# A fused attention and expert layer on eight cores: its query blocks in the order 0, 3, 2, 1, and each stage behind a head at a shorter distance

## The chip, the cores and the metric

The kernel runs on the eight cores of one Trainium2 chip. The cores form two dies of four. Each core works on one of eight independent sequences and runs the same program, so nothing is exchanged between cores. The metric is the time on the device, in microseconds, of the slowest core.

## The reference, cut to what matters

One sequence has 512 tokens of 128 channels. There are 16 heads of 8 channels. Each head has two causal softmax maps over the same queries; their weighted difference is normalised by the sum of its absolute values. A layer of 8 experts and one shared expert follows.

```
x = x + layernorm(attention(layernorm(x)))
x = x + layernorm(experts(layernorm(x)))

# attention
s1 = q @ k1.T * scale;  s2 = q @ k2.T * scale      # causal, per head
attn = softmax(s1) - sigmoid(lambda) * softmax(s2)
attn = attn / max(sum(abs(attn)), 1e-6)
out = (attn @ v) @ Wo.T

# experts
scores = softmax(x @ gate.T);  comb = the two highest scores, the others 0
y = sum over e of comb[:, e] * ((silu(x @ w1[e]) * (x @ w3[e])) @ w2[e])
y = y + (silu(x @ sw1) * (x @ sw3)) @ sw2
```

## The kernel before, in words

**Blocks and ticks.** The 512 queries are cut into four blocks of 128. Because attention is causal, block 0 attends to 128 keys, block 1 to 256, block 2 to 384 and block 3 to 512. One head of one block is a tick: t = 16 * block + head gives 64 ticks (HEADS), and further ticks behind them flush what is left. Every engine runs a loop over the same ticks, and its program is in the order of that loop; each engine executes its own instructions strictly in that order. Semaphores join the engines.

**A head.** TensorE makes the two score maps of a head into one of three banks S (L928, and L931 adds the causal mask; in block 0 L922). VectorE takes the row maximum (L701), ScalarE the exponential with its row sum (L548). This is done up to two ticks ahead where the ring of three banks allows. Then the stages behind a head follow, and each has a lag in ticks. At LAG_C = 2 the coefficient of the second map is worked out: GpSimd does it for blocks 1 to 3 (L489, L490), VectorE for block 0. At LAG_X = 3 the two maps are combined, on VectorE (L821), or on GpSimd for every second head of more than 256 keys (L498, L500). At LAG_XT = 5 TensorE transposes the combined map (L1005), and one tick later ScalarE copies it out (L579) and sums absolute values for heads of more than 256 keys (L585). For shorter heads VectorE makes that sum, one instruction for two heads (L849). At LAG_V = 7 TensorE multiplies four heads with the values (L1029). Heads of 128 and 256 keys are transposed and copied in pairs.

**Behind a block.** `last_values` is the tick in which the last values of a block are made. The times of a block's tail are counted from it: HOPS for TensorE, STEPS for VectorE, STD_ATT and STD_X1 for GpSimd. The tail is a chain: copy of the output (L570), transposes (L944), division (L728), output projection (L953), layernorm, residual, layernorm, transpose to n2T (L958, copied by L766), gate logits (L962), and nine small routing steps on VectorE. From `FFN_START` on, the experts of this block follow as 13 items. An item is two chunks of 128 hidden channels (L985 on TensorE, tanh on ScalarE L564, two products on VectorE L808 and L841). One item is put into a tick while heads run, none between the last head and the last values, and two in a tick after that. The down projections (L1051) go in three batches for blocks 0 to 2, each evacuated by VectorE (L865) and added up by GpSimd (L513, L514), and in nine for the last block. In block 0, in the ticks 1 to LAG_XT - 1, TensorE also runs two filler products of zeros per tick (L992).

**Where the items lie.** Before the change, block 0's items are in ticks 32 to 44, block 1's in 48 to 60, the first three of block 2 in 61 to 63, and the other ten, with the 13 of block 3, behind the last head. All of block 1's heads run with no item beside them. Down batches are written (block, batch): (0,0) is in tick 37, (0,1) in 44, (0,2) in 49, (1,0) in 53, (1,1) in 59 and (1,2) in 63.

The order of loads is not tied to ticks: SyncE stores the split projections and loads the stacks of queries and keys in four groups of four heads, each for all 512 tokens (L386, L393), then the rest of the weights.

## Time and profile before

| | |
|---|---|
| time, median of 3 runs | 215.8 us (215.6 to 218.67) |
| time of the profiled execution | 215.42 us |
| its span, slowest core (core 1) | 214.0 us |
| spans of the eight cores | 203.5 to 214.0 us |
| TensorE busy | 180.9 us, 85% |
| VectorE busy | 159.7 us, 75% |
| ScalarE busy | 133.2 us, 62% |
| GpSimd busy | 102.9 us, 48% |

The span is from the first to the last instruction of a core; 1.4 us of the profiled execution lie around it. The page shows the slowest core. A share of busy time is an average over stretches with different limits: the heads of block 0, the heads of blocks 1 to 3, and the flush behind the last head, which is nearly all TensorE. Stretches are named by the first exponential of a block. On core 0 these are at 16.0, 38.1, 61.4 and 104.0 us, and the last exponential ends at about 153.9 us.

### The profile page before, as it was taken

What the parts mean: (1) busy time and instruction counts of PE and PEld (TensorE: products, weight loads), DVE (VectorE), ACT (ScalarE), POOL (GpSimd) and SP (SyncE); (2) the same over time, 40 slices, a digit from 0 to 9 for tenths busy, and PEclk for the clock granted to TensorE, in tenths of its full rate; (3) what the DMA queues carried; (4) which work ended last, traced back from release to release, by engine and by line L of the source; (5) the groups of instructions that cost most, each with busy time, mean ns of one, the idle gap of its engine ahead of it and who ended that gap; (6) DMA issues with size and microseconds to landing.
All of it is one profiled execution on the core that took longest, in us unless ns stands there. A gap on an engine that the chain in (4) does not pass through costs nothing.

```text
span 214.0 us, 5436 instructions; the slowest of 8 cores (203.5 to 214.0 us)
## 1 busy us (share of the span) xinstructions
PE 180.9 (85%) x1400; PEld 141.1 (66%) x1400; DVE 159.7 (75%) x447; ACT 133.2 (62%) x444; POOL 102.9 (48%) x199
## 2 busy tenths in 40 slices
PE   6799977755589799899899698997986899999980
PEld 2354544433368488678487586686875799999980
DVE  2456999981877988789889989799985177587552
ACT  4158799783447665999998779997982222222200
POOL 6307005850484567657888878578862013212001
PEclk9979996585856969999999999999998898888886
DMA  3726679999100000000000000000000000000000
GB/s 111 259 79 170 147 169 197 294 206 217 23 0 0 3 2 0 6 0 3 2 2 3 0 14 6 0 3 0 3 3 12 3 0 3 0 2 2 15 0 12
DMA packets 8349, 10.54 MB, mean 49 GB/s; under 512 B 864, under 2 KB 7328, under 8 KB 8320
## 3 DMA queue, kind: packets, MB, share of 16 engines
q1 hardware_dynamic: 7904, 10.07, 18.7%
q8 instruction: 12, 0.20, 0.4%
q10 hardware_dynamic: 416, 0.14, 0.2%
q14 instruction: 17, 0.14, 0.2%
HBM read 8.76 MB, written 1.44 MB: 48 GB/s over the span
## 4 chain that ended last, share of the span: by engine, by line
PE 41%; issue 15%; DVE 10%; POOL 10%; SPq 9%; DMA 7%; ACT 4%; POOLq 1%; DVEq 1%; ACTq 0%
PE H L985 11%; PE S L985 6%; DMA k_stack<-k_parts 6%; SPq L393 5%; PE OB L1029 4%; PE OB L1051 4%; PE S L928 3%; PE XB L1005 3%; POOL rz L489 3%; PE S L1051 3%; DVE nm L701 2%; PE YB L1051 2%; ACT ex L548 2%; DMA xin<-x 2%; POOL yacc L513 2%
## 5 line engine op out<-in xcount | busy, mean ns | idle before, releaser
L548 ACT ACTIVATE ex<-S,nm 128x128 f32<-128x128 f32 (+3 forms) x128 | 67.5, 555 | 15.9 <-DVE nm L701 15.8
L701 DVE TENSOR_REDUCE nm<-S 128x1 f32<-128x384 f32 (+3 forms) x88 | 54.7, 634 | 11.3 <-PE S L931 11.1
L928 PE MATMUL S<-k_stack,q_stack 72*128 72x256 bf16 (+2 forms) x96 | 31.3, 363 | 15.8 <-ACT ex L548 8.7
L489 POOL TENSOR_TENSOR rz<-Z,minus_one 128x1 f32<-128x1 f32 x48 | 28.1, 585 | 23.0 <-ACT ex L548 22.7
L985 PE MATMUL H<-n2T,w1s 128*128 128x128 f32 x160 | 28.4, 304 | 3.1 <-DVE gact L841 2.6
L548 ACT ACTIVATION_READ_ACCUMULATOR ex<-S,nm 128x1 f32 x128 | 29.7, 232 | 0.0
L579 ACT COPY xT<-XB 128x512 f32<-128x512 f32 (+2 forms) x45 | 24.0, 534 | 7.8 <-PE XB L1005 7.7
L564 ACT ACTIVATE th<-H 128x256 f32<-128x256 f32 x40 | 15.9, 397 | 20.0 <-PE H L985 19.9
L985 PEld LDWEIGHTS H<-n2T,w1s 128*128 128x128 f32 x160 | 23.2, 209 | 6.5 <-issue 4.6
L1005 PE MATMUL XB<-ident,ex 128*128 128x128 f32 x148 | 26.4, 297 | 1.0 <-DVE ex L821 0.7
L928 PEld LDWEIGHTS S<-k_stack,q_stack 72*128 72x128 bf16 x96 | 9.6, 107 | 26.5 <-issue 25.4
L821 DVE SCALAR_TENSOR_TENSOR ex<-ex,negc 128x128 f32<-128x128 f32 (+3 forms) x49 | 25.7, 537 | 1.0 <-POOL negc L490 0.4
L985 PE MATMUL H<-n2T,w3s 128*128 128x128 f32 x160 | 26.3, 291 | 0.0
L931 PE MATMUL S<-maskb,identb 128*128 128x128 bf16 (+2 forms) x88 | 23.4, 265 | 0.0
L985 PEld LDWEIGHTS H<-n2T,w3s 128*128 128x128 f32 x160 | 23.1, 208 | 0.0
L490 POOL TENSOR_SCALAR negc<-Z,rz,nlam 128x1 f32<-128x1 f32 x48 | 18.8, 392 | 8.8 <-POOL rz L489 8.8
L1005 PEld LDWEIGHTS XB<-ident,ex 128*128 128x128 f32 x148 | 19.6, 155 | 2.9 <-issue 2.0
L808 DVE SCALAR_TENSOR_TENSOR act<-th,H 128x256 f32<-128x256 f32 x40 | 16.3, 411 | 3.6 <-ACT th L564 3.5
L585 ACT ACTIVATE ex<-ex 128x384 f32<-128x384 f32 (+1 forms) x30 | 18.4, 614 | 0.0
L500 POOL TENSOR_TENSOR ex<-scaled,ex 128x384 f32<-128x384 f32 (+1 forms) x15 | 17.0, 1133 | 2.2
L841 DVE TENSOR_TENSOR gact<-act,H 128x256 f32<-128x256 f32 x40 | 16.1, 414 | 1.4 <-DVE act L808 0.7
L1029 PE MATMUL OB<-xT,vpad 128*32 128x128 f32 x320 | 16.4, 311 | 0.0
(151 smaller groups left out, 299.3 us busy)
## 6 DMA issues: line engine op xcount, KB each, us to landing
k_stack<-k_parts SPq DMA_DIRECT2D x24, 96.0 KB
w1s<-w SPq DMA_DIRECT2D x1, 1408.0 KB, 9.4
w3s<-w SPq DMA_DIRECT2D x1, 1408.0 KB, 10.6
q_stack<-q_parts SPq DMA_DIRECT2D x4, 288.0 KB
w2s<-w_full SPq DMA_DIRECT2D x1, 1024.0 KB, 12.5
k_parts<-parts SPq DMA_DIRECT2D x6, 128.0 KB, 2.3
q_parts<-parts SPq DMA_DIRECT2D x3, 128.0 KB, 2.3
w2s<-w_rest SPq DMA_DIRECT2D x1, 384.0 KB, 14.5
```

The lines of the kernel that those rows point to most:

```text
L489: then_wait(gp.tensor_tensor(rz[:, i:i + 1], Z[:, zb, 1, h:h + 1], minus_one[:, :], ALU.pow))
L490: gp.tensor_scalar(negc[:, i:i + 1], Z[:, zb, 0, h:h + 1], rz[:, i:i + 1], nlam[:, h:h + 1], ALU.mult, ALU.mult).then_inc(negc_ready, 1)
L548: ins = nc.scalar.activation(ex[:, u % EXR, m, 0:N], S[f % RING][:, c * N:(c + 1) * N], ACT.Exp, bias=nm[:, u % NMR, m:m + 1], scale=1.0, ...
L579: nc.scalar.copy(xT[:, grp % 2, u % G:u % G + w, 0:N], xt_banks[xt_bank[unit_of[u]]][:, 0:w * N].rearrange("p (w n) -> p w n", n=N)).then_ ...
L701: v.tensor_reduce(dst, src, AX.X, ALU.max, negate=True).then_inc(nm_ready, 1)
L821: v.scalar_tensor_tensor(out=ex[:, buf, 0, 0:N], in0=ex[:, buf, 1, 0:N], scalar=negc[:, u % 4:u % 4 + 1], in1=ex[:, buf, 0, 0:N], op0=ALU. ...
L928: mm(sbank[:, c * N:(c + 1) * N], stacks[0][:, h, j * P:(j + 1) * P], stacks[1 + m][:, h, 0:N], start=(c == 0), stop=False, skip_group_che ...
L931: mm(diagonal, identb[:, :], maskb[:, 0:w, :], start=False, stop=True, skip_group_check=True).then_inc(s_full, 1)
L985: last = mm(hb[:, col:col + P], ws[:, ITEM * i + c, :], n2T[:, b, :], start=True, stop=True)
L1005: last = tr(xt_banks[xt_bank[k]][:, col:col + P], ex[:, u % EXR, 0, c * P:(c + 1) * P], ident[:, :])
L1029: last = mm(OB[QUAD * i:QUAD * (i + 1), g * P:(g + 1) * P], vpad[:, c, G * g + i, :], xT[:, grp % 2, i, c * P:(c + 1) * P], start=(c == 0) ...
L1051: last = mm(products[:, i * D:(i + 1) * D], gact[0:rows, ch, :], w2s[0:rows, ch, :], start=(c == 0), stop=(c == len(groups[e]) - 1))
```

## The change

The blocks of queries are taken in the order 0, 3, 2, 1: the heads of ticks 16 to 31 have 512 keys, those of 32 to 47 have 384, and those of 48 to 63 have 256. In what follows a slot is a group of 16 ticks; before, slot and block were the same. Rows of the input and output and the number of key chunks follow `ORDER`. The lags go from 2, 3, 5, 7 to 1, 2, 3, 5. All slots use the shorter table of a block's tail, so the experts begin 7 ticks behind a block's last values and not 10 in the first two slots. The filler products of L992 depend on LAG_XT and are now in the ticks 1 and 2 only.

As these numbers fall out, the items of the four slots lie in ticks 27 to 39, 43 to 55, 59 to 63 with eight more behind the heads, and the last 13 behind them. The down batches (0,0) to (1,2) are in ticks 32, 41, 45, 48, 57 and 61, and (2,0) is put into tick 69, right behind the last values.

```diff
@@ -39,6 +39,9 @@
...
+    ORDER = (0, 3, 2, 1)
@@ -86,7 +89,7 @@
...
-    LAG_C, LAG_X, LAG_XT, LAG_V = 2, 3, 5, 7
+    LAG_C, LAG_X, LAG_XT, LAG_V = 1, 2, 3, 5
@@ -103,8 +106,8 @@
...
-    HOPS = [HOPS_FIRST] * (NJ - 2) + [HOPS_NEXT, HOPS_LAST]
-    STEPS = [STEPS_FIRST] * (NJ - 2) + [STEPS_NEXT, STEPS_LAST]
+    HOPS = [HOPS_NEXT] * (NJ - 1) + [HOPS_LAST]
+    STEPS = [STEPS_NEXT] * (NJ - 1) + [STEPS_LAST]
@@ -112,11 +115,11 @@
...
-    FFN_START = (10, 10, 7, 7)
-    STD_ATT = (6, 6, 5, 5)
-    STD_X1 = (8, 8, 6, 6)
+    FFN_START = (7, 7, 7, 7)
+    STD_ATT = (5, 5, 5, 5)
+    STD_X1 = (6, 6, 6, 6)
     OSB = (1, 1, 1, 1)
-    GATE_EXP = (11, 11, 8, 8)
+    GATE_EXP = (8, 8, 8, 8)
     STD_OUT = 5
...
-    NO_DOWN = [NO_DOWN_FIRST] * (NJ - 2) + [(0, 1, 2, 3, 4, 6, 7, 8)] * 2
+    NO_DOWN = [(0, 1, 2, 3, 4, 6, 7, 8)] * NJ
...
     def span(t):
 
-        return P * (t // H + 1)
+        return P * (ORDER[min(t // H, NJ - 1)] + 1)
...
-                sp.dma_start(out[b * P:(b + 1) * P, :], yacc[:, b, :]).then_inc(out_stored, 16)
+                sp.dma_start(out[ORDER[b] * P:(ORDER[b] + 1) * P, :], yacc[:, b, :]).then_inc(out_stored, 16)
...
-                        mark["x1"] = note(v.tensor_tensor(x1[:, b, :], aon[:, :], xin[:, b, :], ALU.add))
+                        mark["x1"] = note(v.tensor_tensor(x1[:, b, :], aon[:, :], xin[:, ORDER[b], :], ALU.add))
...
-                            h, j = u % H, u // H
+                            h, j = u % H, ORDER[u // H]
...
-                        for c in range(u // H + 1):
+                        for c in range(ORDER[u // H] + 1):
...
-                j, g = grp // NG, grp % NG
+                slot, g = grp // NG, grp % NG
+                j = ORDER[slot]
...
-                    if g == 0 and j:
-                        pe.wait_ge(o_evac, j)
+                    if g == 0 and slot:
+                        pe.wait_ge(o_evac, slot)
```

TensorE, behind the last heads. `XB` and `S` are banks that take transposed maps, `OB` takes the values, `YB` the transposed output. Before:

```order
L1029 MATMUL OB<-xT,vpad 32x128 x16
L1005 MATMUL XB<-ident,ex 128x128 x4
L1005 MATMUL S<-ident,ex 128x128 x4
L1029 MATMUL OB<-xT,vpad 32x128 x16
L944 MATMUL YB<-ident,osb 128x128 x4
L985 MATMUL S<-n2T,w1s 128x128 x2
```

The same place in the changed kernel, whose line numbers are a little higher:

```order
L1035 MATMUL OB<-xT,vpad 32x128 x8
L1010 MATMUL XB<-ident,ex 128x128 x4
L1035 MATMUL OB<-xT,vpad 32x128 x8
L949 MATMUL YB<-ident,osb 128x128 x4
L1057 MATMUL OB<-w2s,gact 128x128 x8
L990 MATMUL S<-n2T,w1s 128x128 x2
```

The last values are 8 products and no longer 16, one pair of transposed heads goes ahead of them, and a down batch now stands right behind the transposed output.

TensorE, where the last slot's `n2T` is made in the flush. Before:

```order
L985 MATMUL S<-n2T,w1s 128x128 x2
L985 MATMUL S<-n2T,w3s 128x128 x2
L958 MATMUL YB<-ident,n 128x128
L1051 MATMUL S<-w2s,gact 128x128 x9
L985 MATMUL H<-n2T,w1s 128x128 x2
```

In the changed kernel:

```order
L990 MATMUL H<-n2T,w1s 128x128 x2
L990 MATMUL H<-n2T,w3s 128x128 x2
L1057 MATMUL S<-w2s,gact 128x128 x9
L963 MATMUL YB<-ident,n 128x128
L990 MATMUL S<-n2T,w1s 128x128 x2
```

The down batch stood between the transpose and the first item that needs its copy; now it stands ahead of both.

VectorE, in the last slot. Before, heads of 512 keys (`nm` is the maximum, `ex` the combination, `act` and `gact` the products of an item):

```order
L701 TENSOR_REDUCE nm<-S 128x1 x2
L629 TENSOR_SCALAR n<-x,mv_x,rstd_x 128x128
L808 SCALAR_TENSOR_TENSOR act<-th,H 128x256
L841 TENSOR_TENSOR gact<-act,H 128x256
L865 TENSOR_TENSOR yexp<-YB,comb 128x384
```

In the changed kernel, heads of 256 keys:

```order
L706 TENSOR_REDUCE nm<-S 128x2
L813 SCALAR_TENSOR_TENSOR act<-th,H 128x256
L826 SCALAR_TENSOR_TENSOR ex<-ex,negc 128x256
L722 SCALAR_TENSOR_TENSOR den<-Z,sab 128x16
L846 TENSOR_TENSOR gact<-act,H 128x256
L854 TENSOR_REDUCE sab<-ex 128x2
```

One maximum instruction serves both maps of a head, but VectorE combines every head and sums its absolute values, which ScalarE and GpSimd share in the longer heads.

## Rows read from the trace of the kernel before

The windows give for each stretch (us from the span's start) its length, then TensorE, its weight loads, VectorE, ScalarE and GpSimd, then the granted clock, the DMA share and GB/s. In timelines a row has start, length, engine, line, operation, output and inputs, count.

**Rows 1.** Windows of core 0: stretch, length, then busy us and (instructions) as below
```profile
16.00:38.10 22.10, 20.62 (x66) 10.08 (x65) 13.32 (x49) 13.53 (x70) 1.07 (x5) 0.54 0.85 198
38.10:61.40 23.30, 19.06 (x130) 12.23 (x127) 20.94 (x52) 19.12 (x74) 14.77 (x31) 0.65 0.51 123
61.40:104.00 42.60, 38.12 (x344) 30.00 (x337) 36.94 (x100) 33.76 (x114) 27.51 (x53) 0.95 0.01 2
104.00:153.90 49.90, 45.36 (x433) 36.57 (x431) 45.04 (x111) 44.75 (x135) 39.54 (x67) 1.00 0.01 3
153.90:213.80 59.90, 49.96 (x397) 46.98 (x395) 35.14 (x111) 15.68 (x41) 11.70 (x26) 0.81 0.02 5
```

**Rows 2.** Timeline of VectorE, core 0, block 1: start us, us, engine, line, operation
```profile
43.90 0.68 DVE L701 TENSOR_REDUCE nm<-S 128x2 f32<-128x512 f32 x1
44.50 0.47 DVE L821 SCALAR_TENSOR_TENSOR ex<-ex,negc 128x256 f32<-128x256 f32 x1
44.89 0.68 DVE L849 TENSOR_REDUCE sab<-ex 128x2 f32<-128x512 f32 x1
45.48 0.68 DVE L701 TENSOR_REDUCE nm<-S 128x2 f32<-128x512 f32 x1
```

**Rows 3.** Timeline of ScalarE, core 0, block 3, heads of 512 keys
```profile
140.58 0.71 ACT L548 ACTIVATE ex<-S,nm 128x512 f32<-128x512 f32 x1
...
141.24 0.41 ACT L564 ACTIVATE th<-H 128x256 f32<-128x256 f32 x1
141.50 0.62 ACT L579 COPY xT<-XB 128x512 f32<-128x512 f32 x1
141.97 0.69 ACT L585 ACTIVATE ex<-ex 128x512 f32<-128x512 f32 x1
```

**Rows 4.** Timeline of ScalarE, core 0, block 2, heads of 384 keys
```profile
88.56 0.53 ACT L579 COPY xT<-XB 128x384 f32<-128x384 f32 x1
88.92 0.59 ACT L585 ACTIVATE ex<-ex 128x384 f32<-128x384 f32 x1
...
89.44 0.64 ACT L548 ACTIVATE ex<-S,nm 128x384 f32<-128x384 f32 x1
```

**Rows 5.** Timeline of VectorE, core 0, behind the last head
```profile
176.74 0.72 DVE L841 TENSOR_TENSOR gact<-act,S 128x256 f32<-128x256 f32 x2
177.37 0.55 DVE L865 TENSOR_TENSOR yexp<-OB,comb 128x384 f32<-128x384 f32 x1
...
181.40 0.29 DVE L766 COPY n2T<-YB 128x128 f32<-128x128 f32 x1 [0.70 <-PE YB L958]
```

**Rows 6.** Timeline of TensorE, core 0, block 0
```profile
23.53 1.91 PE L992 MATMUL XB<-zeros 128*128 128x512 bf16 x4
...
27.77 0.63 PE L1005 MATMUL XB<-ident,ex 128*128 128x128 f32 x2
```

**Rows 7.** Timeline of ScalarE, core 0: the last exponential
```profile
153.04 0.69 ACT L548 ACTIVATE ex<-S,nm 128x512 f32<-128x512 f32 x1
```

**Rows 8.** Timeline of TensorE, core 0, behind the last head
```profile
161.69 1.09 PE L1005 MATMUL S<-ident,ex 128*128 128x128 f32 x4 [1.99 <-DVE ex L821]
162.70 4.50 PE L1029 MATMUL OB<-xT,vpad 128*32 128x128 f32 x32
168.02 0.63 PE L944 MATMUL YB<-ident,osb 128*128 128x128 f32 x4 [0.82 <-ACT osb L570]
...
177.79 0.71 PE L985 MATMUL H<-n2T,w1s 128*128 128x128 f32 x4
178.32 0.71 PE L985 MATMUL H<-n2T,w3s 128*128 128x128 f32 x4
```

**Rows 9.** Busy time of core 0 in a short stretch of block 1
```profile
43.00:46.00 3.00, 2.65 (x14) 1.91 (x12) 3.00 (x6) 2.57 (x11) 2.32 (x6) 0.50 0.97 195
```

**Rows 10.** Timeline of GpSimd, core 0, block 3
```profile
123.57 0.55 POOL L489 TENSOR_TENSOR rz<-Z,minus_one 128x1 f32<-128x1 f32 x1
...
124.64 0.55 POOL L489 TENSOR_TENSOR rz<-Z,minus_one 128x1 f32<-128x1 f32 x1
```

More of the change, by code:

```diff
@@ L192, in build @@
         both = [(t, 0), (t, 1), (t + 1, 0), (t + 1, 1)]
-        fit = max(1, 512 // (P * (t // H + 1)))
+        fit = max(1, 512 // span(t))
         fit = 4 if fit >= 4 else 2 if fit >= 2 else 1
@@ L213, in abs_on_act @@
     def abs_on_act(t):
-        return t // H >= 2 and t < HEADS - ABS_LAST and (ABS_2 if t // H == 2 else ABS_3)[t % 4] == 1
-    x_on_pool = [u // H >= 2 and u < HEADS - POOL_LAST and (POOL_2 if u // H == 2 else POOL_3)[u % 4] == 1 for u in range(HEADS)]
+        size = ORDER[min(t // H, NJ - 1)]
+        return size >= 2 and t < HEADS - ABS_LAST and (ABS_2 if size == 2 else ABS_3)[t % 4] == 1
+    x_on_pool = [size >= 2 and u < HEADS - POOL_LAST and (POOL_2 if size == 2 else POOL_3)[u % 4] == 1
+                 for u in range(HEADS) for size in [ORDER[u // H]]]
     XT_RING = 3
```

## The prediction

> **What bounds the kernel now.** I read the page first. TensorE is busy for 85% of the span, but the chain that ended last is only 41% TensorE. So I cut the span of core 0 (213.8 us) into stretches [rows 1]. The columns after the length are TensorE, its weight loads, VectorE, ScalarE and GpSimd, then the granted clock as a share of 2.4 GHz. Look at the third and fourth of them. In the heads of block 1 VectorE is busy for 20.94 of 23.3 us, in block 2 for 36.94 of 42.6, in block 3 for 45.04 of 49.9, where ScalarE has 44.75 as well. VectorE is thus the fuller engine in each of the three, 102.9 of 115.8 us. Behind the last head it is TensorE, 49.96 of 59.9 us. Block 0 is TensorE at 1.2 GHz: 20.62 of 22.1 us at a mean clock of 0.54.
>
> The change therefore trades work between stretches with different owners, and a total of busy time doesn't show its worth. It moves work from the flush (TensorE's) into the heads (VectorE's), and it pairs heads and items anew.
>
> **The heads of the last three slots.** I count, for each slot, what is taken from and added to the old stretch with heads of the same length. The steps from one start to the next are these. On VectorE a maximum of 256 keys takes 0.60 us, a combination 0.39, the absolute sum of two heads 0.59 [rows 2], so a head of 256 keys is 1.3 us. One item is two pairs of products at 0.63 us for two [rows 5], taken as 0.66. On ScalarE at 512 keys an exponential is 0.66, a tanh 0.26, a copy 0.47 [rows 3] and the absolute sum about 0.63 (its duration is 0.69); at 384 keys copy and sum are 0.36 and 0.52 [rows 4].
>
> *Slot 1 (512 keys), against block 3.* It has 5 items where block 3 had 16: ScalarE loses 11 x 0.26 = 2.9 us. Copy and sum trail their head by 4 ticks, before by 6. Block 3's stretch held six of 384 keys (0.88 each) and ten of 512 (1.10); this one holds two pair copies (0.36) and twelve of 512: -5.3 + 0.7 + 2.2 = -2.4. ScalarE: 44.75 - 2.9 - 2.4 = 39.5. VectorE loses 11 x 0.66, three down evacuations, a block's output and some routing, but gets the sums of the pairs: about 35.5. ScalarE is now the fuller one.
>
> *Slot 2 (384 keys), against block 2.* 13 items in both. ScalarE: three pair copies and ten of 384 before (1.1 + 8.8), four of 512 and twelve of 384 now (4.4 + 10.6), so 33.76 + 5.1 = 38.9. VectorE stays near 36. One down batch is added.
>
> *Slot 3 (256 keys), against block 1.* VectorE: 20.94 + 13 x 0.66 for items + 2.6 for routing + 0.9 for a block's output + 3 x 0.47 for down batches (0.55 long each, rows overlap by 0.08) + 0.8 for the rest of a tail = 35.2. ScalarE has about 25 and idles.
>
> The fullest engine has 39.5 + 38.9 + 35.2 = 113.6 us, where it had 102.9. The old stretches lasted 12.9 us longer than that sum. The same loss again gives 126.5 us, 10.7 more than 115.8: the upper bound. The lower one is VectorE's total alone. What moves in is two items (1.3 us) and 3.0 us net of heads and outputs that lay behind the last head, and 1.0 moves out into slot 0: 102.9 + 3.5, and with 12.9 again 119.3, 3.5 more. I take 124, **+8.2**, nearer the upper end, because no reordering lends ScalarE's slack in slot 3 to slot 1; a little less, as block 2's loss of 5.7 us holds its start at a low clock, which falls away.
>
> **Slot 0.** Four filler products fall away. Four took 1.91 us here, and one more transposed pair (0.63) comes in [rows 6]. TensorE is the bound, so **-1.3**. If its clock were high the gain would be half.
>
> **The flush.** The last exponential starts at 153.04 [rows 7] and ends, with its row sum, at 153.8; the output's transposes start at 168.02 [rows 8]: 14.2 us. In it stand the last transposes (1.09, at 1.2 GHz) and 4.50 us of 32 matmul rows for the last values, ordered by head so that each waits for its copy. With two key chunks and not four there are 16 rows, 2.25 us. New sum: GpSimd ends the coefficient of the last head 3.0 us behind the exponential (one takes 1.07 us [rows 10], and the three adds of a down batch, up to 0.6 each, stand between the last two); then combination 0.5, transposes 0.6, copy 0.45, values 2.25, copy and transposes' start 0.7 and waits 0.5: 8.0. That is **-6.2**.
>
> Of 23 items behind the heads, 21 are left. Half an item's products take 0.53 us at the clock of 0.81 that rules there [rows 8], an item 1.07: two are worth **-2.0** (between 1.8 at full clock and 2.1).
>
> One gap opens. Before, a down batch stood between the transpose of n2 and the first item that waits for its copy. Now nothing does, while VectorE has an evacuation (0.55) and the copy (0.29) [rows 5] ahead of it: **+1.0**, between 0.7 and 2.6 if VectorE is behind with its items too.
>
> **Sum.** 8.2 - 1.3 - 6.2 - 2.0 + 1.0 = -0.3 us. Against the profiled execution of 215.42 us that is 215.1. The median shown is 0.4 above it: **215.5 us**.
>
> **Costed at nothing.** The shorter lags themselves: GpSimd's loop takes a coefficient one tick ahead of VectorE's combination, before and after, and it starts when the row sum is there, whatever the tick. From combination to transpose there was room of two ticks and now is of one, 2.4 us or more, which covers VectorE's combination; that of GpSimd is the third rival. Without that cover the price is the third rival's. Loads: slot 1 now needs the last group of key stacks after twelve heads of 2.4 us instead of 1.5. SyncE's queue is unchanged but for the output row addresses.
>
> **The rivals.**
>
> *The engines fit together better (faster).* If VectorE's total alone rules, the heads cost 119.3 and not 124: 215.5 - 4.7 = 210.8, and down to 209 if the down batches hurt less. For it speaks that before, at 90% in block 3, both engines were full at once without harm [rows 1]. Against it, that they cannot both be full in slot 3. It decides where slot 1 lasts under 39.5 us. 0.26.
>
> *The low clock reaches slot 1 (slower).* In block 1 TensorE was granted 0.50, 1.2 GHz, with its records 2.65 of 3.00 us busy [rows 9]. What a head of 512 keys needs of TensorE at 2.4 GHz is an estimate from block 3 [rows 1]: 45.36 us, less 16 items at 0.87 (0.53 x 0.81 x 2, [rows 8]) and four down batches of about as many products as two items each (7 to 9 us), leaves 22 to 24 us, 1.4 a head. At 1.2 GHz that is 2.8 us, more than ScalarE's 2.4 without an item. Against the 2.5 us that slot 1 averages in the forecast it costs 16 x 0.3 = 5 us: 220.5. Speaking against it: these heads give TensorE more to do than those of 256, so the clock may rise sooner. It decides if the clock stays at 1.2 GHz for more than eight heads. 0.18.
>
> The Trainium skill, page TensorE: Matmul & The Clock Gate, section Part 1 on the clock gate, says that the slow clock is the default and activity releases it, which speaks against taking filler products away. On core 0 the fillers at 23.5 us ran at the low clock anyway, so here the trace gives the rule nothing to lose; by the rule alone the -1.3 would become zero or a loss.
>
> *GpSimd comes late (slower).* At the shorter lag VectorE reaches a combination a tick sooner behind the exponential. In block 3 GpSimd was busy for 39.54 of 49.9 us [rows 1], so it has little slack; the adds of a down batch (up to 1.9 us) may make it late by half to one microsecond more than before, six times. 3 to 6 us: 218.5 to 221.5. 0.10.
>
> *None of them:* the forecast, 212 to 220, the likeliest case, 0.46.
>
> **How the numbers follow.** A measurement of this kernel tells about 2% from no change, 211.5 and 220.1 us. Faster by more: two thirds of the first rival, 0.18, and 0.05 of the forecast's edge, together 0.23. Slower by more: 0.12 of the clock rival, 0.05 of GpSimd's and 0.05 of the forecast's edge, 0.22. Within: 0.55. The range runs from the first rival's time, a little beyond, to the second's: 209 to 222.
>
> **What would show it.** Slot 1 lasts 41 to 44 us with ScalarE the fullest; slot 2 42 to 44; slot 3 38 to 41 with VectorE above 88% and ScalarE near 25 us. From the last exponential to the output's transposes 8 us. Between the transpose of n2 and the next item a gap of 1 us. The last exponential ends near 160.8 us. I am wrong if slots 1 to 3 together last under 119 or over 128 us, or if the flush isn't 6 to 8 us shorter.

## The result, and the profile after

| | median us | runs | profiled execution, its time |
|---|---|---|---|
| before | 215.7 | 4 (214.89 to 218.67) | 215.42, core 0's span 213.8 |
| changed | 228.98 | 4 (225.66 to 229.77) | 229.75, core 0's span 224.6 |

The ratio is 1.0534 (95% interval 1.0383 to 1.0685): slower, and outside the range of 209 to 222. Timed again on another chip, the changed kernel took 224.84 us, ratio 1.0409 (1.0309 to 1.051). The ratio leaves out executions in which one die was over 1% longer at a lower granted clock, and the profiled one is such: cores 4 and 5 took 228.1 and 228.2 us at a mean clock of 0.76, so I read core 0, which at 224.6 us and 0.84 is the longest of the other six.

The windows of core 0 after the change, cut like [rows 1] at the first exponential of each slot and 0.9 us behind the start of the last one; the columns are those of [rows 1]. With 512 keys that is the end of the exponential. With 256 keys it ends 0.3 us sooner, here at 168.00 us. So wherever 256 keys come last, here and in the table of the experiments, slot 3 is shown 0.3 us too long and the flush 0.3 us too short.

```profile
16.10:40.90 24.80, 20.11 (x65) 9.61 (x63) 14.24 (x52) 13.95 (x71) 1.08 (x5) 0.53 0.86 219
40.90:85.10 44.20, 36.48 (x247) 22.76 (x248) 33.87 (x78) 38.87 (x111) 30.44 (x48) 0.72 0.16 41
85.10:130.70 45.60, 41.20 (x398) 33.81 (x396) 37.02 (x96) 38.48 (x130) 32.47 (x59) 0.96 0.01 2
130.70:168.30 37.60, 33.55 (x318) 28.88 (x315) 33.40 (x92) 26.40 (x100) 21.88 (x47) 0.95 0.01 4
168.30:224.60 56.30, 43.38 (x330) 40.30 (x330) 31.70 (x103) 11.05 (x28) 9.89 (x23) 0.86 0.02 5
```

Against [rows 1], slot 0 is 2.7 us longer (24.8 for 22.1), slots 1 to 3 are 11.6 us longer (127.4 for 115.8) and the flush is 3.6 us shorter (56.3 for 59.9). These three make the 10.8 us of this core's span, but for 0.1 us of a later start. The time of the profiled execution grew by 14.3 us, because its slowest core is now 3.6 us longer than core 0 and was 0.2 us longer before. The prediction had -1.3, +8.2 and -7.2, so each of the three came out 3 to 4 us worse. Of the two engines that the prediction compared, ScalarE is the fuller in slots 1 and 2 (38.87 and 38.48 us) and VectorE in slot 3 (33.40), as worked out ahead. The stretches outlast that sum of 110.75 us by 16.7, before by 12.9. The comparison left TensorE out, though, and its column is the largest in slot 2 (41.20 us) and in slot 3 (33.55), as it was before in blocks 2 and 3 (38.12 and 45.36 us in [rows 1]).

Slot 0 loses its time at its end. The timeline of TensorE, core 0; the bracket is its idle time and what ended it.

```profile
33.65 0.64 PE L1010 MATMUL XB<-ident,ex 128*128 128x128 f32 x2
36.30 0.58 PE L933 MATMUL S<-k_stack,q_stack 72*128 72x512 bf16 x1 [2.02 <-ACT ex L553]
...
39.44 0.58 PE L933 MATMUL S<-k_stack,q_stack 72*128 72x512 bf16 x1 [1.43 <-ACT ex L553]
...
41.84 0.58 PE L933 MATMUL S<-k_stack,q_stack 72*128 72x512 bf16 x1 [1.29 <-ACT ex L553]
```

Of the first four score maps of 512 keys, one stands ahead of these rows, and the other three wait 2.02, 1.43 and 1.29 us for an exponential. There are three banks for scores. A fill of 128-key maps puts four maps of two heads into a bank, a fill of 512-key maps one. The planner lets a fill be made a tick behind the first head of the fill whose bank it takes, but only if its own maps are of 256 keys or fewer (`2 * span(t0) <= 512`). The first fills of slot 1 get no such tick and ask for a bank that exponentials of the same tick still read, and TensorE, which works its list in order, stands still with everything behind it.

The flush, the same view. The last exponential ended at 168.00; L1035 are the values, L949 the output's transposes, L1057 a down batch, L990 the products of items.

```profile
173.76 0.63 PE L1010 MATMUL XB<-ident,ex 128*128 128x128 f32 x4 [2.22 <-DVE ex L826]
...
177.19 1.09 PE L949 MATMUL YB<-ident,osb 128*128 128x128 f32 x4 [0.82 <-ACT osb L575]
178.07 4.21 PE L1057 MATMUL OB<-w2s,gact 128*128 128x128 f32 x16
182.08 1.06 PE L990 MATMUL S<-n2T,w1s 128*128 128x128 f32 x4
182.93 1.06 PE L990 MATMUL S<-n2T,w3s 128*128 128x128 f32 x4
...
191.02 2.17 PE L1057 MATMUL S<-w2s,gact 128*128 128x128 f32 x18
193.46 0.30 PE L963 MATMUL YB<-ident,n 128*128 128x128 f32 x1 [0.27 <-DVE n L634]
195.56 1.19 PE L990 MATMUL S<-n2T,w1s 128*128 128x128 f32 x4 [1.79 <-DVE n2T L771]
196.54 1.06 PE L990 MATMUL S<-n2T,w3s 128*128 128x128 f32 x4
197.39 1.06 PE L990 MATMUL S<-n2T,w1s 128*128 128x128 f32 x4
```

The output's transposes start at 177.19, 9.2 us behind the last exponential, where it was 14.2 in [rows 8]: 5.0 less. Then the clock takes it back: after the 2.22 us of waiting ahead of 173.76 and two shorter waits the down batch takes 4.21 us, where the one of 18 products at 191.02 took 2.17, and half an item steps by 0.85 (182.08 to 182.93). The gap at n2's transpose, which I had at 1.0 us, is 1.79, and behind it the items step by 0.85 again (196.54 to 197.39).

### The profile page after: what moved, and what is told of

The parts are those of the page before. It is cut to its first block, busy times and chain, and to the rows that moved or that the text cites. A ratio compares the mean times of both kernels' runs of the same rounds, so it can differ in the third digit from the quotient of the medians.

```text
span 228.2 us, 5438 instructions; the slowest of 8 cores (220.2 to 228.2 us)
## 1 busy us (share of the span) xinstructions
PE 198.4 (87%) x1396; PEld 152.0 (67%) x1396; DVE 159.8 (70%) x444; ACT 136.8 (60%) x448; POOL 103.2 (45%) x201
## 4 chain that ended last, share of the span: by engine, by line
PE 65%; issue 11%; DVE 11%; ACT 7%; POOL 2%; DMA 1%; DVEq 1%; POOLq 0%; ACTq 0%
PE H L990 19%; PE S L933 7%; PE XB L1010 7%; PE S L927 6%; PE YB L1057 6%; PE OB L1035 5%; PE S L936 4%; PE OB L1057 3%; PE S L990 3%; ACT ex L553 3%; DVE nm L706 2%; DMA xin<-x 1%; PE S L1057 1%; DVE ex L826 1%; DVE act L813 1%
## 5 line engine op out<-in xcount | busy, mean ns | idle before, releaser
L706 DVE TENSOR_REDUCE nm<-S 128x1 f32<-128x512 f32 (+3 forms) x88 | 54.8, 634 | 16.6 <-PE S L936 16.3
L494 POOL TENSOR_TENSOR rz<-Z,minus_one 128x1 f32<-128x1 f32 x48 | 27.0, 562 | 44.5 <-ACT ex L553 44.4
L933 PE MATMUL S<-k_stack,q_stack 72*128 72x512 bf16 (+2 forms) x96 | 36.2, 410 | 10.8 <-ACT ex L553 10.2
L1010 PE MATMUL XB<-ident,ex 128*128 128x128 f32 x160 | 32.9, 332 | 3.0 <-DVE ex L826 2.3
L990 PE MATMUL H<-n2T,w1s 128*128 128x128 f32 x164 | 31.4, 323 | 1.1 <-DVE gact L846 0.6
L990 PE MATMUL H<-n2T,w3s 128*128 128x128 f32 x164 | 29.6, 312 | 0.0
L990 PEld LDWEIGHTS H<-n2T,w1s 128*128 128x128 f32 x164 | 26.1, 227 | 5.1 <-issue 3.9
L1010 PEld LDWEIGHTS XB<-ident,ex 128*128 128x128 f32 x160 | 23.2, 171 | 8.5 <-issue 8.3
L990 PEld LDWEIGHTS H<-n2T,w3s 128*128 128x128 f32 x164 | 26.3, 229 | 0.0
L933 PEld LDWEIGHTS S<-k_stack,q_stack 72*128 72x128 bf16 x96 | 10.4, 112 | 22.2 <-issue 21.5
L505 POOL TENSOR_TENSOR ex<-scaled,ex 128x512 f32<-128x512 f32 (+1 forms) x16 | 19.4, 1211 | 2.4
L590 ACT ACTIVATE ex<-ex 128x512 f32<-128x512 f32 (+1 forms) x32 | 19.3, 604 | 0.0
L1057 PE MATMUL YB<-w2s,gact 128*128 128x128 f32 (+2 forms) x104 | 16.5, 319 | 1.6 <-DVE aon L634 1.6
L1057 PEld LDWEIGHTS YB<-w2s,gact 128*128 128x128 f32 (+2 forms) x104 | 15.0, 226 | 3.2 <-issue 2.6
```

Of the source, the lines that this page charges most:

```text
L494: then_wait(gp.tensor_tensor(rz[:, i:i + 1], Z[:, zb, 1, h:h + 1], minus_one[:, :], ALU.pow))
L505: gp.tensor_tensor(ex[:, buf, 0, 0:N], scaled[:, 0:N], ex[:, buf, 0, 0:N], ALU.add).then_inc(x_pool, 1)
L590: nc.scalar.activation(X, X, ACT.Abs, accum_out=sab[:, (u // H) % 2, u % H:u % H + 1]).then_inc(abs_ready, 1)
L706: v.tensor_reduce(dst, src, AX.X, ALU.max, negate=True).then_inc(nm_ready, 1)
L933: mm(sbank[:, c * N:(c + 1) * N], stacks[0][:, h, j * P:(j + 1) * P], stacks[1 + m][:, h, 0:N], start=(c == 0), stop=False, skip_group_che ...
L990: last = mm(hb[:, col:col + P], ws[:, ITEM * i + c, :], n2T[:, b, :], start=True, stop=True)
```

## The experiments

For every kernel I took the first exponential of each slot from ScalarE's timeline, on each of the eight cores, and formed the slots' lengths. The table has their medians over the cores of the profiled execution. "Heads" is slots 1 to 3 together. Ratios are to the kernel before on the same chip, with their interval; a dash: no interval could be formed. An asterisk marks the parts of the change that a kernel has. Each row is one execution, and that of the kernel before is from another chip than the rest. The cores of one execution differ, too: their heads range from 113.8 to 122.6 us in the kernel before, over 3 to 3.5 us in order only, tables only, old lags and old tables, over 2.1 us in lags only and over 0.9 us in order undone. I take the difference of two medians as good to about 1 us, an estimate from these ranges.

| kernel | order | tables | lags | slot 0 | slot 1 | slot 2 | slot 3 | heads | flush | ratio |
|---|---|---|---|---|---|---|---|---|---|---|
| before | | | | 20.6 | 23.2 | 42.8 | 49.9 | 116.4 | 56.1 | 1 |
| order only | * | | | 24.0 | 37.1 | 42.8 | 39.8 | 119.8 | 54.3 | 1.0342 (1.0228 to 1.0456) |
| tables only | | * | | 21.0 | 28.0 | 42.9 | 48.8 | 119.6 | 57.0 | 1.0119 (0.9812 to 1.0427) |
| lags only | | | * | 19.6 | 27.4 | 42.2 | 51.4 | 120.4 | 50.8 | 0.998 (0.9934 to 1.0027) |
| order undone | | * | * | 20.6 | 29.8 | 43.3 | 49.8 | 122.9 | 50.7 | - |
| old lags | * | * | | 23.7 | 40.2 | 44.9 | 39.0 | 123.2 | 54.5 | 1.0511 (1.0422 to 1.06) |
| old tables | * | | * | 23.0 | 42.5 | 42.5 | 40.8 | 125.8 | 55.0 | 1.0575 (1.0462 to 1.0687) |
| changed, again | * | * | * | 23.7 | 43.5 | 44.9 | 38.0 | 126.3 | 54.2 | 1.0409 (1.0309 to 1.051) |

### The parts, one at a time and together

Order only is the changed kernel with the old tables and lags:

```diff
-    LAG_C, LAG_X, LAG_XT, LAG_V = 1, 2, 3, 5
+    LAG_C, LAG_X, LAG_XT, LAG_V = 2, 3, 5, 7
-    HOPS = [HOPS_NEXT] * (NJ - 1) + [HOPS_LAST]
+    HOPS = [HOPS_FIRST] * (NJ - 2) + [HOPS_NEXT, HOPS_LAST]
```

and so on for the other tables of the change. The other five differ by the same lines and by `ORDER = (0, 1, 2, 3)`.

> The order 0, 3, 2, 1 alone; lags 2, 3, 5, 7 and the tables of block tails as before the change. The order theory (heads and items are paired so that ScalarE fills slots 1 and 2 and VectorE slot 3, and the clock stays low in slot 1) expects at least 8 of the 11 us: 224 to 228 us. The lag theory (GpSimd and the transposes come late at the short lags) expects 214 to 219 us.

> The lags 1, 2, 3, 5 alone; order 0, 1, 2, 3 and the old tables. The order theory expects 213 to 217 us: the fillers that fall away and a shorter end behind the last head give 1 to 3 us, and nothing is lost. The lag theory expects 220 us or more.

> The changed kernel with the old lags 2, 3, 5, 7: order and tables changed. The order theory expects it within 3 us of the changed kernel, 224 to 230 us, since the end behind the last head gets longer again; the lag theory expects 214 to 219 us.

> Only the step tables of the change (a block's tail and its expert products from tick 7 of the next slot for every block), with the old order of blocks 0, 1, 2, 3 and the old lags 2, 3, 5 and 7. With the new order, these tables made the kernel slower by about 1.7 % of the kernel before (1.0342 without them, 1.0511 with them, both with the old lags). If the tables cost that wherever they stand, this kernel takes 1.01 to 1.02 of the kernel before. If they cost it only because the expert products then fall three ticks earlier into a 512-key slot that follows slot 0 at TensorE's low clock, this kernel stands within 1 % of the kernel before: its slot 1 has 256 keys and idle time on every engine.

> The changed kernel with the order of blocks alone put back to 0, 1, 2, 3: new lags and new tables stay. If the order carries the loss, as the run with the order alone suggests, this kernel stands at 0.99 to 1.01 of the kernel before (the lags alone gave 0.998). If the short tables and short lags together cost by themselves, by bringing more of a block's tail in front of the heads, it is 1.015 or more. Its slots 1 to 3 should be near 25, 42 and 51 us in the first case.

> New order and new lags with the old step tables (expert products of the first two blocks from tick 10, their tail over more ticks). Slots 1 to 3 together took 119.7 us with the new order alone, about 123 with the new tables added and 126.5 with the new lags too. If tables and lags each cost their share wherever they stand, this kernel's slots 1 to 3 take 123 to 124 us and the kernel 1.03 to 1.04 of the kernel before. If the lags cost only together with the early tail, they take 120 to 121 us and the kernel 1.01 to 1.03.

The order alone gave 219.43 us against 211.73 of the kernel before, the lags alone 209.89, order and tables with the old lags 222.42. None of the three lies in a range that was expected, in part because those ranges took the kernel before at 215.7 us, and on this chip it took 211.73. By the ratios the order carries most of the loss in time, and the lags cost nothing as a whole. That whole is made of two things of opposite sign, though. Among the heads each part costs by itself: the order 3.4 us (3.1 by the true end of its slot 3), the tables 3.2, the lags 4.0, together 10.6, where all three at once cost 9.9 (10.4 in the first timing). Not all of the 4.0 need be waiting: with lags only VectorE is busy for 47.6 us in slot 3, before for 45.0, and for 30.0 us in the flush, before for 35.1 (core 0), so shorter lags also bring work of the flush in among the heads. Outside the heads they part: the lags save 1.0 in slot 0 and 5.3 in the flush, the order loses 3.4 in slot 0 and saves 1.8 in the flush. With the new order and the new tables the lags cost 3.1 us, with the new order and the old tables 6.0 (125.8 for 119.8, where 123 to 124 or 120 to 121 was expected, and a ratio of 1.04 at most). The last figure hides two groups of cores of one execution. Slot 1 of old tables, core 0 and then core 3:

```profile
39.90:80.20 40.30, 33.19 (x225) 18.77 (x226) 29.48 (x61) 37.03 (x108) 30.68 (x49) 0.73 0.37 89
40.30:83.90 43.60, 38.69 (x222) 23.21 (x223) 29.49 (x61) 37.37 (x108) 30.96 (x49) 0.59 0.30 68
```

The same program takes 3.3 us more where the granted clock is 0.59 and not 0.73, with nearly the same busy time of VectorE and ScalarE. Cores 3 to 6 have 43.5 to 43.6 us at 0.59 to 0.63, cores 0 to 2 have 40.3 to 40.7 us at 0.68 to 0.73, and among the heads these three are 3.7 to 4.2 us longer than the median of order only. So the lags cost about 4 us there too, and the rest goes with the low clock of slot 1.

Tables only stays inconclusive as a ratio, since its interval reaches from -2% to +4%; its heads say +3.2. For the order undone no interval could be formed; its profiled execution took 213.18 us, where the kernel before had a median of 215.8, and its other three took 220.4 to 221.6 us. Its eight cores agree on slots 2 and 3 within 0.1 us. Slots of 25, 42 and 51 us were expected of it if the order carried the loss; slot 1 has 29.8, so tables and lags cost without the new order too. The changed kernel's second timing, 1.0409, lies a little under the 1.045 to 1.065 expected.

The windows of slots 1 to 3, order only, core 0:

```profile
40.50:77.70 37.20, 30.96 (x201) 15.56 (x193) 27.89 (x57) 34.68 (x100) 26.81 (x44) 0.64 0.32 75
77.70:120.50 42.80, 39.74 (x394) 31.49 (x386) 35.77 (x95) 38.57 (x131) 32.27 (x56) 0.99 0.01 2
120.50:160.30 39.80, 35.59 (x329) 31.41 (x328) 34.97 (x101) 28.66 (x108) 25.98 (x56) 0.96 0.01 4
```

The 512-key slot is 37.2 us here and the fullest engine, ScalarE, has 34.68. It has fewer items than in the changed kernel, as they begin at tick 10 behind a block's last values and not at 7.

### Which of the two swaps in the order

```diff
-    ORDER = (0, 3, 2, 1)
+    ORDER = (0, 1, 3, 2)
```

> The changed kernel with the order of blocks 0, 1, 3, 2. If the loss is in putting a 512-key slot right behind slot 0 (transition of the score banks from 128 to 512 keys, DMA-fed start, low clock, no idle time beside the tail of block 0), this kernel has slots near 21, 29, 50 and 43 us and stands within 1 % of the kernel with order 0, 1, 2, 3, new lags and new tables: 0.99 to 1.01 of the kernel before. If the loss is in the short last slot, which leaves expert products of the slot ahead to the flush and so lengthens it, half of it remains: 1.01 to 1.03.

Ratio 1.0024 (0.9974 to 1.0075), slots 19.7, 29.9, 49.4 and 45.2, flush 51.9. The first theory holds, though the last slot is longer than the 43 us that it expected. A 384-key slot in the last place is dearer by 1.9 us than in the third, but slot 0 is unharmed. The loss of the order comes with 512 keys right behind slot 0 and 256 keys at the end: there the 256-key slot takes 38.0 us for 29.8, while the 512-key slot falls only from 49.8 to 43.5.

### ScalarE in slots 1 and 2

The absolute sums on ScalarE take 8 columns and not the head's row; this leaves out most of these sums.

```diff
-                        X = ex[:, u % EXR, 0, 0:span(u)]
+                        X = ex[:, u % EXR, 0, 0:8]
```

> The changed kernel with ScalarE's absolute sums taken over 8 columns only in place of the head's whole row; that leaves out most of those sums, and ScalarE's time for them falls by about half a microsecond each. ScalarE is busy 38.9 of slot 1's 44.2 us and 38.5 of slot 2's 45.6 us. If ScalarE sets the pace of these slots, as the prediction's sum had it, each shortens by about what ScalarE's busy time falls, 3 to 5 us, and the kernel is 5 to 9 us faster than the changed one. If TensorE at its low clock sets the pace of slot 1, only slot 2 shortens: 2 to 4 us in all, with slot 1 within 1 us of before.

```profile
40.60:80.60 40.00, 34.06 (x247) 21.13 (x248) 32.23 (x78) 34.08 (x111) 30.06 (x47) 0.77 0.29 62
80.60:123.30 42.70, 38.86 (x397) 32.57 (x396) 37.48 (x95) 34.00 (x130) 32.14 (x59) 1.00 0.01 2
123.30:160.40 37.10, 31.49 (x317) 27.25 (x315) 33.45 (x93) 25.32 (x99) 22.25 (x48) 1.00 0.01 4
```

Set beside the changed kernel's second run on the same core (43.9 us with ScalarE at 38.60, then 44.9 with 38.86), ScalarE has 4.5 us less in slot 1 and slot 1 is 3.9 shorter, and 4.9 less in slot 2, which is 2.2 shorter; there TensorE stays the fullest (38.86 of 42.7). Slot 3 is 0.7 us shorter. Slot 2 has 42.6 or 42.7 us on seven of the cores and 43.1 on one. Slot 1 does not fall everywhere, though. Core 1, where the changed kernel's second run had 43.0 us with ScalarE at 38.39:

```profile
40.10:83.10 43.00, 35.72 (x247) 22.08 (x248) 34.02 (x78) 34.17 (x111) 30.34 (x48) 0.75 0.29 67
```

ScalarE lost 4.2 us here and the slot lost nothing; TensorE is now the fullest, with half of the slot still at 1.2 GHz. Three cores have 40.0 us, the others 41.9 to 43.0, and the medians are 41.9 for 43.5. The profiled execution took 218.58 us, the other three 226.2 to 227.4. So ScalarE paces slot 1 nearly one for one on three cores, in part or not at all on the others, and slot 2 in part. That TensorE is what holds the others is argued from its busy time, not shown.

### The low clock in slot 1

```diff
+                if t == LAG_XT + 1:
+                    pe.wait_ge(rest_ready, 3)
...
+                for _ in range(3 if 12 <= t < 18 else 1 if 18 <= t < 27 else 0):
+                    mm(HB[1][:, :], zeros[:, 0:P], zeros[:, :], start=True, stop=True)
```

> The changed kernel with filler products of zeros, of 512 columns each, in slot 1: three more a tick in ticks 12 to 17 and one a tick in ticks 18 to 26. Nothing of the result uses them. In the changed kernel the granted clock is 0.50 from 19 to 58 us and again from 70 to 76 us, and a quarter of slot 1 takes 11.4 us. If the low clock is what makes slot 1 long, and more products raise it, the granted clock reaches 1.00 within slot 1, its quarters fall to about 9.7 us, and the kernel is 3 to 5 us faster than the changed one. If TensorE is already working without pause at the low clock, the added products only lengthen it: at 0.43 us each (512 columns at 1.2 GHz) 27 of them add up to 11 us and the kernel is 3 to 11 us slower than the changed one.

The run also has TensorE wait at tick 4 for a step of VectorE for which it otherwise waits at the first item; the quarter of slot 0 in which that falls keeps its length (8.3 us for 8.2). Windows of slot 1, first of the changed kernel, then of this one, whose third row is the whole slot, core 0:

```profile
46.00:49.00 3.00, 2.80 (x12) 1.19 (x11) 3.00 (x6) 2.41 (x8) 2.67 (x4) 0.50 0.67 162
49.00:52.00 3.00, 2.80 (x14) 1.09 (x16) 2.05 (x5) 2.80 (x9) 2.36 (x5) 0.50 0.02 5
```

```profile
46.00:49.00 3.00, 2.36 (x13) 0.99 (x12) 3.00 (x7) 2.54 (x8) 2.30 (x4) 1.00 0.84 240
49.00:52.00 3.00, 2.34 (x16) 1.33 (x14) 2.64 (x5) 2.62 (x8) 2.65 (x4) 1.00 0.78 158
42.70:85.90 43.20, 34.87 (x264) 22.44 (x263) 32.96 (x75) 38.57 (x111) 30.36 (x48) 0.88 0.19 44
```

The granted clock was 1.00 from 43 to 55 us, 0.88 over the slot where it was 0.72, and the slot took 43.2 us where it took 44.2. Its second, third and fourth quarter last 10.8, 11.4 and 13.7 us, against 11.4, 11.4 and 13.8. On cores 6 and 7, with 0.96 and 0.92 over the slot, it took 42.2 us, where the changed kernel has 43.0 to 44.3 on its eight cores. The kernel took 229.81 us; on core 0 the added products made slot 0 longer (26.5 for 24.8 us) by more than slot 1 got shorter. Both theories miss: the low clock was there, and lifting it was worth 1 to 2 us, since ScalarE, busy for 38.2 of these 42.2 us, is nearly as full. The prediction's rival of the low clock priced it at 5 us in slot 1. In this kernel that price is too high; with the old tables, above, four cores paid 3.3 us.

### The banks at the end of slot 0

The rule that gives a fill an extra tick asks for the new fill's key length; here it asks for that of the fill whose bank it takes.

```diff
-    made_at = [min(t0, fills[f - RING][0] + (2 * span(t0) <= 512)) if f >= RING
+    made_at = [min(t0, fills[f - RING][0] + (2 * span(fills[f - RING][0]) <= 512)) if f >= RING
```

> The changed kernel, but a map of 512 keys that takes the bank of a pair of 128-key heads is made a tick later, so that TensorE does not wait for an exponential of the same tick at the end of slot 0. The theory of this wait (rows of 1.3 to 2.0 us idle for ScalarE, three times) expects slot 0 to end 3 us earlier and 222 to 225 us against 226 to 229. The rival, that the wait only moves into slot 1, expects under 1 us.

```profile
34.77 0.59 PE L933 MATMUL S<-k_stack,q_stack 72*128 72x512 bf16 x1 [0.16 <-ACT ex L553]
...
36.44 0.58 PE L933 MATMUL S<-k_stack,q_stack 72*128 72x512 bf16 x1 [0.55 <-ACT ex L553]
```

The waits of 2.02, 1.43 and 1.29 us are now 0.16, 0.55 and 0.25, and slot 0 lasts 20.0 us for 23.8 (medians). So changing the rule takes these waits and 3.8 us of slot 0 away. The ratio is 1.0497 (1.0413 to 1.0581), between the 1.0409 and 1.0534 of the changed kernel on other chips; no run sets the two beside each other on one chip, so the gain is shown in slot 0 and not in the time.

The rule does not make the waits alone. With the lags 2, 3, 4 and 6 (a run of a later section) it is the same, but of these three maps only the first waits, for 0.36 us, and the one behind them waits 0.76 us (core 0; in the changed kernel that one did not wait):

```profile
35.41 0.58 PE L933 MATMUL S<-k_stack,q_stack 72*128 72x512 bf16 x1 [0.36 <-ACT ex L553]
...
39.49 0.58 PE L933 MATMUL S<-k_stack,q_stack 72*128 72x512 bf16 x1 [0.76 <-ACT ex L553]
```

Its slot 0 has 19.8 us. The old rule asks for the three maps that wait in ticks 12, 14 and 16, the new one asks for the first two of them a tick later. At a lag of 3 or 5 a pair of 128-key heads is transposed in even ticks, at 4 in odd ones. So the kernels with the long waits have each of the three fills and a pair's transposes in one tick. The new rule parts them for two of the three, the lag of 4 for all. That this is the cause was not tested.

### The flush

Filler products of zeros where TensorE waits: 3 and 7 in the ticks of the last transposes, 1 and 3 around the last values, 7 behind n2's transpose.

```diff
+                warm = {HEADS + LAG_XT - 2: 3, HEADS + LAG_XT - 1: 7, HEADS + LAG_V - 1: 1, HEADS + LAG_V: 3}.get(t, 0)
+                if warm:
+                    y_wait(("attT", NJ - 1))
+                for _ in range(warm):
+                    mm(YB[:, :], zeros[:, 0:P], zeros[:, :], start=True, stop=True)
```

> The changed kernel once more, so that the runs beside it are read against it on one chip. 1.045 to 1.065 of the kernel before, if the 1.0534 of its first timing holds on another chip.

> The changed kernel with filler products of zeros (512 columns each, nothing of the result uses them) where TensorE waits behind the last head: 10 ahead of the last transposes, 1 ahead of the last values, 3 ahead of the output transposes and 7 between the last n2T transpose and the first expert products of the last slot. In the changed kernel the granted clock is 0.50 from 177 to 182 us and a down batch takes 4.21 us, and items run in steps of 1.06 us until 185 us and again at 196 to 199 us. If that clock is what the flush lost, the down batch takes about 2.2 us, the items run in steps of 0.53 us, and the flush is 3 to 5 us shorter (52 to 53 us for 56.4). If the flush waits for VectorE's chain (n2, gate, router) and TensorE's clock is covered, it stays within 1 us.

```profile
169.35 2.33 PE L1006 MATMUL YB<-zeros 128*128 128x512 bf16 x10
171.64 0.63 PE L1019 MATMUL XB<-ident,ex 128*128 128x128 f32 x4
...
174.63 0.63 PE L949 MATMUL YB<-ident,osb 128*128 128x128 f32 x4
175.10 2.34 PE L1066 MATMUL OB<-w2s,gact 128*128 128x128 f32 x16
177.27 0.61 PE L993 MATMUL S<-n2T,w1s 128*128 128x128 f32 x4
177.72 0.61 PE L993 MATMUL S<-n2T,w3s 128*128 128x128 f32 x4
```

The down batch takes 2.34 us and half an item 0.45. The flush is 50.8 us on every core (50.7 to 50.9), where the changed kernel beside it had 53.5 to 56.5. The ratio falls from 1.0409 to 1.0236 (1.0171 to 1.0301); one of the four executions took 234.48 us and is not in it.

```diff
+                if t == last_values[-1] + HOPS_LAST["n2T"][0] + 1:
+                    for _ in range(7):
+                        mm(XB[:, :], zeros[:, 0:P], zeros[:, :], start=True, stop=True)
```

These last lines stand ahead of the tick's items. The same edit on the order undone and, with 4 for the first 3 and without the last 7, on the kernel before:

> The changed kernel with the order put back to 0, 1, 2, 3 (new lags and tables stay) and the same fillers in the flush. A candidate to beat both: 0.97 to 0.99 of the kernel before if TensorE's clock in the flush is worth 1 to 3 us there, 0.98 to 1.00 if the fillers change nothing (the kernel with the order put back showed spans of 208.7 to 211.8 us against about 213 of the kernel before).

> The kernel before with filler products of zeros where TensorE waits behind the last head (4 and 7 ahead of the last two heads' transposes, 1 ahead of the last values, 3 ahead of the output transposes). In the profiled run of the kernel before the last values took 4.50 us on core 0 and 2.46 us on core 2, and their flushes 60.0 and 51.9 us. If the idle time of 1.2 and 2.0 us ahead of them lets the clock fall on some of the cores and the slowest of them sets the time, fillers bring every core to about 52 us and the kernel to 0.96 to 0.98 of the kernel before. If the lower clock there has another cause, it stands at 0.99 to 1.01.

The first gave 213.43 us, 0.9931 (0.9897 to 0.9966), the second 210.16 us, 0.9946 (0.9897 to 0.9994). These are the two kernels of this study whose interval lies below 1, by 0.7 and 0.5 per cent. In the first the fillers did nothing for the flush, 51.2 us with them and 50.7 without: its cores had no flush longer than 51.5 us to begin with. The second was expected at 0.96 to 0.98 and missed: its flush is 52.0 to 52.6 us on every core, as the theory said, but the slowest core is now one whose slot 2 is 43.7 us, where the fastest core has 41.5. The kernel before, on another core of the profiled execution, shows that the flush of [rows 8] was a bad one:

```profile
159.70 0.63 PE L1005 MATMUL S<-ident,ex 128*128 128x128 f32 x4 [1.99 <-DVE ex L821]
160.26 2.46 PE L1029 MATMUL OB<-xT,vpad 128*32 128x128 f32 x32
163.54 0.63 PE L944 MATMUL YB<-ident,osb 128*128 128x128 f32 x4 [0.82 <-ACT osb L570]
```

Core 2 waited the same 1.99 us, then ran the values in 2.46 us, not 4.50, and ended its flush in 51.9 us, not 60.0.

### Both repairs

> The changed kernel with both repairs: the first 512-key maps are given the extra tick (slot 0 was 3 to 4 us shorter for it) and fillers in the flush (5.4 us shorter there against the same chip's changed kernel on most cores 3.5). If the two add up, slot 0 takes 20 to 21 us, the flush 51, the span of a core is 213 to 214 us and the kernel stands at 1.00 to 1.01 of the kernel before, with the growth of slots 1 to 3 the one loss left, offset by the shorter flush. If the gain of slot 0 is given back in slot 1, it stands at 1.02.

Slot 0 19.6 us, heads 126.1, flush 50.8, ratio 1.0273 (1.0185 to 1.0361). In the stretches the two add up: 7.7 us less over the three than the changed kernel, and the spans have the median of 213.3 us expected (209.5 to 216.0). The ratio is higher than the 1.00 to 1.01 expected, as this chip's kernel before is at 211.48 us and not at 215, and it is not below that of the fillers alone, 1.0236 on another chip. So the time shows the fillers' gain and not that of the banks. What is left stands among the heads, 126.1 against 115.6 in the kernel before with fillers.

### Which lag costs

The changed kernel with `2, 3, 4, 6`, and with `1, 3, 4, 6` for the four lags:

> The changed kernel with lags 2, 3, 4 and 6 in place of 1, 2, 3 and 5: coefficients and combination at their old distance, transposes and values one tick nearer than of old. With all lags old, slots 1 to 3 took about 123 us, with all new 126.5. If the loss is in the short way from the exponential over the coefficients to the combination (VectorE and GpSimd then wait for ScalarE's sum of the same or the last tick), this kernel has 123 us like the old lags. If it is in the transposes and values that follow too closely on the combination, it has 125 to 126.

> The changed kernel with lags 1, 3, 4 and 6: only the coefficient is a tick early, combination, transposes and values are as in the run with 2, 3, 4 and 6, which had slots 1 to 3 at 123.3 us. If the cost is that VectorE and GpSimd take up the coefficient right behind the exponential and wait there with the rest of their queue behind them, it stays at 125 to 126.5 us. If the cost is that the combination, two ticks behind the exponential, waits for the coefficient of the tick before, it is 123 to 124 us.

The heads took 123.3 us with the first, as with the old lags (123.2), and 126.8 with the second. So with the new order and tables the cost is in the coefficient's lag alone: head t's coefficient is now asked for in tick t + 1. These two kernels have the same work among the heads (VectorE 100.7 and 100.5 us on core 2), so this is no work moved in from the flush. As times the two are alike, 218.72 us (ratio 1.0367, 1.0303 to 1.0431) and 218.35, as the second has the shorter flush (52.6 for 55.1). The waits of slot 2, core 2, first with 2, then with 1; us in total, times, the longest:

```profile
POOL rz L494 <- ACT ex L553: 3.0, 4, 1.2
DVE n L634 <- POOL rstd_x L460: 0.2, 1, 0.2
ACT ex L553 <- DVE nm L706: 1.4, 3, 0.6
```

```profile
POOL rz L494 <- ACT ex L553: 6.2, 6, 1.7
DVE n L634 <- POOL rstd_x L460: 1.2, 1, 1.2
ACT ex L553 <- DVE nm L706: 3.2, 5, 1.1
```

GpSimd waits 6.2 us for exponentials where it waited 3.0. VectorE's normalisation waits 1.2 us for the reciprocal deviation, which stands behind that wait in GpSimd's list, not 0.2, and ScalarE's exponentials wait 3.2 us for a maximum of VectorE, not 1.4. The three waits are rows; that one makes the next is argued, not shown, and on this core slot 2 differs by 0.8 us only (45.5 for 44.7). By the medians slot 1 has 2.2 of the 3.5 us and slot 2 has 1.4. The latter lies between two groups: four cores took 46.7 to 47.0 us at a granted clock of 0.96, the other four 45.4 to 45.5 at 1.00, and with a lag of 2 all eight took 44.5 to 45.2 at 1.00.

Both kernels also have a slot 0 of 19.4 to 19.8 us without the repair of the banks; the section on the banks has what is known of it.

The middle lags and the fillers on the kernel before:

> The kernel before (its order and tables) with lags 2, 3, 4 and 6 and the fillers behind the last head. With the fillers alone its flush was 52.0 us and the ratio 0.9946. If the middle lags cost nothing among the heads and save a tick's wait in slot 0 and behind the last head, as in the new order (slot 0 19.8 for 20.6), the ratio is 0.98 to 0.99. If the nearer transposes cost in the old order, as all short lags did (4 us over slots 1 to 3), it is 0.995 to 1.01.

210.83 us, 0.9976 (0.9943 to 1.0009): no gain, as the second case has it. Against the kernel before with fillers the heads are 118.1 us for 115.6 and the flush is 53.4 for 52.0.

## Why the prediction was wrong

**The busy times came near, the allowance on top did not.** Of VectorE and ScalarE the fuller has 38.87, 38.48 and 33.40 us for the forecast 39.5, 38.9 and 35.2: 110.75 for 113.6. "I take 124, +8.2" put 10.4 us on top of that sum, at most 12.9, and 16.7 were there: that term was too small. The kernel with order and tables but the old lags has 123.2 us (median), close to 124. But on core 0 its fullest engines have 36.0, 39.9 and 34.4 us, 110.3 in all, with 13.3 on top: two errors of opposite sign, so it is luck that the total was met. The step "VectorE is thus the fuller engine in each of the three" also passed over TensorE, whose 38.12 and 45.36 us in blocks 2 and 3 are more than VectorE's 36.94 and 45.04; shortening ScalarE's sums by 4.9 us in slot 2 gave 2.2 us only, with TensorE the fullest there. And the lower bound has a slip: 1.3 + 3.0 - 1.0 is 3.3 and not 3.5, so 119.1. Slot 1 was to last 41 to 44 us and lasts 44.2, slot 2 42 to 44 and lasts 45.6, slot 3 38 to 41 and lasts 37.6: each lies just outside.

**The first failed step is "Costed at nothing. The shorter lags themselves".** Among the heads the kernels with short lags are 3 to 4 us longer in three pairs, and about 4 us in the fourth (new order, old tables) on the cores without the lowest clock. In the new order, where the change stands, the lag of the coefficient alone makes 3.5 us of it. The step said that GpSimd "starts when the row sum is there, whatever the tick". It looked at the coefficient itself and not at what stands behind it in GpSimd's list. With a lag of one GpSimd waits 6.2 us for exponentials in slot 2, not 3.0, and the reciprocal deviation of the block's tail stands behind such a wait. That the 3.5 us come about in this way is argued. The third rival, GpSimd late, named the engine and 3 to 6 us, and set the price on six combinations behind down batches; the price was about right, and so far as the runs show the place was another.

**The second failed step is slot 0, "TensorE is the bound, so -1.3".** The quarter with the fillers got shorter by 1.3 us (8.2 for 9.5), as said. But slot 0 came out 2.7 us longer: the step looked only at what is removed, not at the seam. The first 512-key fills reuse banks of 128-key fills, and the rule that places them was made for lengths that grow by one block. That cost 3.8 us, shown by changing the rule; a lag of 4 for the transposes avoids it too, by a way that was not tested. The rule asks `span(t0)`, which the diff redefines, so this was there to be seen.

**The third failed step is the flush's "-6.2" and "-2.0".** The way from the last exponential to the output's transposes came out at 9.2 us, 8.0 were forecast: 5.0 us gained and not 6.2. The greater error was in what it was taken from and in what follows. The 14.2 us of [rows 8] hold a values step at the low clock that other cores of the same execution ran in 2.46 us, and the shorter chain now has its own waits, behind which a down batch and the next items run at 1.2 GHz. With the clock held up by fillers in both, the flush is 52.0 us before and 51.0 after (50.8 in the table's measure): the change is worth 1.0 us there, not 7.2. The +1.0 us for the gap at n2 was 1.79, within its bounds of 0.7 to 2.6, but the items behind it at the low clock were not in the sum.

**The rivals.** Slots 1 to 3 at 119.3 us did not come: ScalarE's slack in slot 3 (11 us idle) stays there. The low clock did reach slot 1, with 0.50 from 19 to 58 us in the changed kernel. Its condition came and its price was wrong: 1 to 2 us and not 5, as ScalarE was nearly as slow. In the flush TensorE's waits of up to 2.22 us were followed by 1.2 GHz. The Trainium skill's page TensorE: Matmul & The Clock Gate, in Part 1, has the slow clock as the default that activity lifts. In the flush this trace agrees: with products of zeros in these waits the down batch took 2.34 us and not 4.21. Three misses of one sign, 4.0 + 3.4 + 3.6 = 11.0 us on core 0, carried the time past a range that held each of them alone. The time missed by more, 228.98 for 215.5 us; in the profiled execution two cores were 3.6 us longer than core 0.

## What to carry to other kernels

Before a flush or any other stretch with idle time is priced from one core, compare the cores of the same execution: a step at the low clock on one of them is no property of the work, and a shorter chain can buy new waits that put the clock back. When lengths are reordered, walk through each rule that hands out banks by length at the seam where they jump. And a lag that is "free" for its own instruction can be paid by what stands behind it in the list of an in-order engine.

## What was not expected of the hardware

A wait of TensorE of 1.99 us was followed by values in 4.50 us on core 0 and in 2.46 us on core 2 of the same execution of the same program. With 21 products of zeros in the waits of the changed kernel's flush (10 of them took 2.33 us) all eight cores had flushes within 0.2 us of each other, where they had been 3 us apart (53.5 to 56.5), and 8 us in the kernel before (51.8 to 60.0). In the changed kernel TensorE stayed at 0.50 from 19 us, in slot 0, to 58 us, in slot 1, though its records were busy for 2.80 of 3.00 us in the two windows shown; 27 products of zeros lifted it to 1.00 from 43 to 55 us. With the old tables slot 1 of one program took 40.3 us on core 0, at a granted clock of 0.73, and 43.6 us on core 3, at 0.59.
